# A fused four-stage transformer block: high parts first in the products, and another order of steps

### What is the reference?

```python
# x: (8, 256, 512), float32; one sequence of 256 rows for each core
x = x + ln(attention(ln(x)))          # qkv with bias, rope, 32 heads of 16 on 8 kv heads, causal softmax, dense with bias
x = x + ln(base_and_lora(ln(x)))      # x @ base_W.T, plus the 2 best of 28 experts of rank 8
x = x + ln(taylor_and_ffn(ln(x)))     # 6 orders of a Taylor series over 128 points, plus
                                      # (silu(x @ gate.T) * (x @ up.T)) @ down.T, 1248 wide
x = x + ln(ffn(ln(x)))                # (silu(x1) * x2) @ w3.T + b3, with x1, x2 the halves of x @ w12.T + b12
# ln(v) = (v - mean) / sqrt(var + 1e-5), without scale or shift
```

### What was edited?

A product is no longer four steps of one block of 128 inputs with all three passes. It is still four steps and 12 matmuls, but the first two steps take the high part of the activations only (two blocks each, against the weights' high and low parts: 4 matmuls), and the last two the low part of the activations (two blocks each: 2 matmuls). For kv, q, dense, the gate and up products of the last feed-forward, and the down products other than the narrow one, the wait for the activations' low part moves from the first step to the third, and the first waits for the high part. The steps of ORDER are listed anew. No matmuls over zeros are added ahead of the first product. The list of steps is cut below to its beginning, a stretch around the dense product of tile 1, and its end.

```diff
@@ -67,41 +67,42 @@
 ORDER = """
-stats.0 lntr.0 kv.0 kv.0.1 norm.0 xlo.0 kv.0.2 kv.0.3 xhi.0 q.0 w.0 bias.0 lntr.1 q.0.1 stats.1 w.1 w.2 q.0.2
-norm.1 q.0.3 evac.0 xhi.1 kv.1 bias.0.1 ktr.0 q.1 ropek.0 xlo.1 kv.1.1 rope.0 qlo.0 w.3 w.4 q.1.1 qhi.0 kv.1.2
-kkeep.0 evac.1 qkeep.0 qkeep.0.1 q.1.2 ropek.1 max.0 kv.1.3 qtr.0 w.5 max.1 qtr.0.1 qtr.0.2 scores.0 scores.1
-rope.1 q.1.3 qkeep.0.2 ktr.1 max.2 max.3 probt.0 exp.0 scores.2 exp.1 kkeep.1 probt.1 plo.0 phi.0 max.4
...
-tayin.0.3 phi.20 xhi.0.2 probt.22 exp.22 pv.20 w.13 g.0 w.14 pv.21 tayt.0 plo.19 probt.23 ctx.15 phi.21 pv.22
-pv.23 xlo.0.2 plo.20 g.0.1 ctxtr.1 max.23 exp.23 phi.22 tayd.0 phi.23 dense.1 dense.1.1 dense.1.2 dense.1.3
-ctx.19 tayd.0.1 tayd.0.2 tayd.0.3 tayt.0.1 g.0.2 g.0.3 plo.21 u.0 powers.0 plo.22 lntr.1.1 u.0.1 plo.23 moeh.1
-moeh.1.1 moeh.1.2 hhi.0.1 ctx.23 chi.1 moeh.1.3 w.15 base.1 base.1.1 hlo.0.1 clo.1 base.1.2 bstat.1 w.16
-base.1.3 back.1 moet.1 moed.1 silu.0 u.0.2 u.0.3 norm.1.1 xlo.1.1 xhi.1.1 tayd.0.4 w.17 route.1 tayd.0.5 htr.0
...
-htr.1.2 d.1.7 back.0.2 d.1.8 silu.1.2 hlo.1.5 hhi.1.5 d.1.9 lntr.0.3 g.0.12 w.31 u.0.12 g.0.13 norm.0.3
-bstat.1.2 g.0.14 w.32 g.0.15 xlo.0.3 back.1.2 u.0.13 xhi.0.3 lntr.1.3 u.0.14 norm.1.3 u.0.15 g.1.12 u.1.12
-u.1.13 u.1.14 xhi.1.3 xlo.1.3 silu.0.3 w.33 htr.0.3 g.1.13 hhi.0.6 g.1.14 w.34 g.1.15 hmul.0.3 u.1.15 hlo.0.6
-silu.1.3 hmul.1.3 d.0.12 d.0.13 htr.1.3 d.0.14 d.0.15 hlo.1.6 d.1.12 d.1.13 bstat.0.3 d.1.14 hhi.1.6 fix.0.3
-back.0.3 bstat.1.3 back.1.3 fix.1.3 d.1.15
+stats.0 norm.0 xhi.0 w.0 bias.0 stats.1 w.1 w.2 norm.1 bias.0.1 xlo.0 ropek.0
+lntr.0 rope.0 xlo.1 xhi.1 evac.0 w.3 w.4 qhi.0 qlo.0 kkeep.0 ropek.1 max.0 
+max.1 evac.1 qkeep.0 max.2 qkeep.0.1 w.5 qkeep.0.2 max.3 kv.0 exp.0 
+rope.1 exp.1 kkeep.1 exp.2 plo.0 kv.0.1 q.0 kv.0.2 phi.0 phi.1 exp.3 plo.1 kv.0.3 lntr.1 q.0.1 qhi.1
+qkeep.0.3 q.0.2 q.0.3 ktr.0 max.4 qlo.1 kv.1 kv.1.1 q.1 phi.2 kv.1.2 plo.2 max.5 exp.4
+phi.3 ctx.1 kv.1.3 max.6 exp.5 phi.4 exp.6 qkeep.1 qtr.0 qtr.0.1 qtr.0.2 scores.0 exp.7 plo.3 ktr.1
...
+bstat.0.1 max.21 pv.14 base.0.2 scores.19 exp.19 back.0.1 moet.0 scores.20 fix.0.1 exp.20 plo.19 w.12 phi.19
+phi.20 base.0.3 pv.15 exp.21 norm.0.2 probt.18 max.22 plo.20 moed.0 ctx.15 xlo.0.2 scores.21 exp.22 xhi.0.2 w.13
+scores.22 probt.19 phi.21 pv.16 probt.20 pv.17 scores.23 w.14 max.23 exp.23 plo.21 probt.21 phi.22 pv.18
+lntr.0.2 ctx.19 pv.19 tayin.0 tayin.0.1 tayin.0.2 tayin.0.3 pv.20 w.15 powers.0 probt.22 phi.23 g.0 plo.22
+plo.23 probt.23 ctx.23 hlo.0.1 hhi.0.1 tayt.0 clo.1 pv.21 bstat.1 chi.1 w.16 back.1 pv.22 w.17 hhi.0.2 pv.23
+g.0.1 norm.1.1 ctxtr.1 dense.1 hlo.0.2 xhi.1.1 xlo.1.1 dense.1.1 dense.1.2 route.1 dense.1.3 tayd.0 tayd.0.1
+w.18 g.0.2 fix.1.1 hhi.1 tayt.0.1 g.0.3 tayd.0.2 w.19 tayd.0.3 hlo.1 bstat.1.1 u.0 lntr.1.1 tayd.0.4 silu.0
...
+d.0.6 w.30 g.1.8 u.1.9 hhi.1.4 htr.1.1 d.1.3 htr.0.2 hhi.0.5 d.0.7 hlo.0.5 w.31 silu.1.2 u.1.10 g.1.9 hlo.1.4
+g.1.10 hhi.1.5 bstat.0.2 u.1.11 d.0.8 hmul.1.2 d.0.9 g.1.11 d.1.4 back.0.2 d.1.5 d.1.6 htr.1.2 w.32 hlo.1.5
+norm.0.3 fix.1.2 d.1.7 d.1.8 bstat.1.2 d.1.9 xlo.0.3 lntr.0.3 g.0.12 u.0.12 u.0.13 u.0.14 xhi.0.3 back.1.2
+norm.1.3 g.0.13 g.0.14 xlo.1.3 xhi.1.3 lntr.1.3 w.33 silu.0.3 g.0.15 u.0.15 hmul.0.3 w.34 u.1.12 hhi.0.6 hlo.0.6
+g.1.12 u.1.13 htr.0.3 g.1.13 silu.1.3 hhi.1.6 fix.1.3 hmul.1.3 u.1.14 hlo.1.6 g.1.14 g.1.15 u.1.15 d.0.12 d.0.13
+bstat.0.3 htr.1.3 d.0.14 back.0.3 d.0.15 d.1.12 bstat.1.3 d.1.13 d.1.14 back.1.3 d.1.15 fix.0.3
 """
@@ -249,6 +250,9 @@
 
         PASSES = ((0, 0), (0, 1), (1, 0))
 
+        HALVES = (((0, 0, 0), (0, 0, 1), (1, 0, 0), (1, 0, 1)), ((2, 0, 0), (2, 0, 1), (3, 0, 0), (3, 0, 1)),
+                  ((0, 1, 0), (1, 1, 0)), ((2, 1, 0), (3, 1, 0)))
+
         def split_wait(eng, i):
 
             if i < FIRST_LO:
@@ -283,15 +287,18 @@
             n = 2 * H // per_pair
             return ring[:, (PAIR[name] + k // per_pair) % RING, a, (k % per_pair) * n:(k % per_pair + 1) * n]
 
-        def product(pe, bank, t, name, k, done, per_pair=2, first=True, final=True):
-
-            if k % per_pair == 0:
-                split_wait(pe, PAIR[name] + k // per_pair)
-            for n, (a, b) in enumerate(PASSES):
+        def product(pe, bank, t, name, n, lo_done, count, done, per_pair=2, final=True):
+
+            passes = HALVES[n]
+            for x, (k, a, b) in enumerate(passes):
+                if n < 2 and x == 0 and k % per_pair == 0:
+                    split_wait(pe, PAIR[name] + k // per_pair)
+                if n == 2 and x == 0 and lo_done is not None:
+                    pe.wait_ge(lo_done[t], count)
                 ins = pe.matmul(bank, xT[t][:, a, k * P:(k + 1) * P], weight(name, k, b, per_pair),
-                                start=first and k == 0 and n == 0, stop=final and k == KT - 1 and n == 2,
+                                start=n == 0 and x == 0, stop=final and n == 3 and x == 1,
                                 skip_group_check=True)
-            if k == KT - 1 and done:
+            if n == 3 and done:
                 ins.then_inc(done[t], 1)
 
         def transposes(pe, bank, blocks):
@@ -752,15 +759,17 @@
 
             def kv(t, k):
                 if k == 0:
-                    pe.wait_ge(xlo_done[t], 1)
+                    pe.wait_ge(xhi_done[t], 1)
                 bank = PTb[t][:, 0:2 * KW]
-                product(pe, bank, t, "kv", k, None, per_pair=4, final=False)
+                product(pe, bank, t, "kv", k, xlo_done, 1, None, per_pair=4, final=False)
                 if k == KT - 1:
                     pe.wait_ge(bias_done, 1)
                     bias(bank, bqkv, BKV, kv_done, t)
 
             def q(t, k):
-                product(pe, Ob[t][:, :], t, "q", k, None, final=False)
+                if k == 0:
+                    pe.wait_ge(xhi_done[t], 1)
+                product(pe, Ob[t][:, :], t, "q", k, xlo_done, 1, None, final=False)
                 if k == KT - 1:
                     bias(Ob[t][:, :], bqkv, BQ, q_done, t)
 
@@ -837,8 +846,8 @@
 
             def dense(t, k):
                 if k == 0:
-                    pe.wait_ge(clo_done[t], 1)
-                product(pe, Ob[t][:, :], t, "dense", k, None, final=False)
+                    pe.wait_ge(chi_done[t], 1)
+                product(pe, Ob[t][:, :], t, "dense", k, clo_done, 1, None, final=False)
                 if k == KT - 1:
                     pe.wait_ge(bias_done, 2)
                     bias(Ob[t][:, :], blate, 0, dense_done, t)
@@ -846,10 +855,10 @@
             def moeh(t, k):
                 if k == 0:
                     pe.wait_ge(xlo_done[t], 2)
-                product(pe, Tb[t][:, 0:256], t, "lora_a", k, moeh_done, per_pair=4)
+                product(pe, Tb[t][:, 0:256], t, "lora_a", k, None, 0, moeh_done, per_pair=4)
 
             def base(t, k):
-                product(pe, Ob[t][:, :], t, "base", k, base_done, final=False)
+                product(pe, Ob[t][:, :], t, "base", k, None, 0, base_done, final=False)
 
             def moet(t):
                 pe.wait_ge(hs_ready[t], 1)
@@ -861,6 +870,13 @@
                 for n, (a, b) in enumerate(PASSES):
                     ins = pe.matmul(Ob[t][:, :], hT[t][0:rows_of, a, f * P:(f + 1) * P], weight(name, m, b)[0:rows_of],
                                     start=first and n == 0, stop=final and n == 2, skip_group_check=True)
+                return ins
+
+            def down_half(t, name, n, first, final):
+
+                for x, (f, a, b) in enumerate(HALVES[n]):
+                    ins = pe.matmul(Ob[t][:, :], hT[t][:, a, f * P:(f + 1) * P], weight(name, f, b),
+                                    start=first and x == 0, stop=final and x == 1, skip_group_check=True)
                 return ins
 
             def moed(t):
@@ -873,7 +889,7 @@
             def tayin(t, k):
                 if k == 0:
                     pe.wait_ge(xlo_done[t], 3)
-                product(pe, Tb[t][:, 0:256], t, "up_gate", k, tayin_done, per_pair=4)
+                product(pe, Tb[t][:, 0:256], t, "up_gate", k, None, 0, tayin_done, per_pair=4)
 
             def tayt(t, n):
                 orders = ((0, 1, 2, 3), (4, 5, 6))[n]
@@ -896,14 +912,15 @@
 
                 c, k = n // KT, n % KT
                 if c == 3 and k == 0:
-                    pe.wait_ge(xlo_done[t], 4)
+                    pe.wait_ge(xhi_done[t], 4)
                 if c >= 1 and k == 0:
 
                     pe.wait_ge(hmul_done[t], c)
                 if name == "u" and c == 0 and k == 0:
                     pe.wait_ge(powers_ready[t], NORD)
                 w = 2 * P if c == 2 else H
-                product(pe, banks_of[t][:, 0:w], t, f"{name}{c}", k, done, per_pair=4 if c == 2 else 2)
+                product(pe, banks_of[t][:, 0:w], t, f"{name}{c}", k, xlo_done if c == 3 else None, 4, done,
+                        per_pair=4 if c == 2 else 2)
 
             def htr(t, c):
                 pe.wait_ge(hmul_done[t], c + 1)
@@ -915,10 +932,15 @@
                 c, f = n // KT, n % KT
```

(49 more changed lines are left out.)

### What did one profiled run look like?

The page is one execution under the profiler, slowest core; times in us unless marked ns, Lnnn a source line. Parts: engine busy times, 40 slices in busy tenths (PEclk is TensorE's granted clock), DMA queues, the critical chain, the costliest instruction groups (busy, mean ns, idle before and its releaser), DMA issues.

```text
span 190.6 us, 2696 instructions; the slowest of 8 cores (187.6 to 190.6 us)
## 1 busy us (share of the span) xinstructions
PE 153.7 (81%) x952; PEld 122.2 (64%) x952; DVE 110.5 (58%) x252; ACT 109.4 (57%) x195; POOL 101.0 (53%) x76
## 2 busy tenths in 40 slices
PE   0269995897968696866897899999999997799870
PEld 0167874775857474645665586888788985578650
DVE  1286697899799969995261664531122037724573
ACT  2467799999888478932357637215655243426310
POOL 8779991000039857660562795513797852925511
PEclk9999999699999969988999999999999999999999
DMA  5997173000003643693033345340345652000002
GB/s 154 264 290 195 42 208 124 2 2 3 0 0 101 183 107 110 175 268 112 0 112 113 97 133 206 113 114 0 110 127 203 206 138 99 0 0 0 0 1 109
DMA packets 6208, 20.12 MB, mean 106 GB/s; under 512 B 690, under 2 KB 1074, under 8 KB 6196
## 3 DMA queue, kind: packets, MB, share of 16 engines
q1 hardware_dynamic: 6196, 19.96, 35.2%
HBM read 19.43 MB, written 0.52 MB: 105 GB/s over the span
## 4 chain that ended last, share of the span: by engine, by line
PE 55%; DVE 15%; ACT 13%; POOL 7%; issue 6%; DMA 2%; POOLq 0%; ACTq 0%; DVEq 0%
PE bank L291 32%; PE bank L862 12%; PE bank L299 8%; POOL weights_hi_lo L372 6%; ACT probs L472 5%; DVE bn_stats L552 2%; ACT weights_hi_lo L424 2%; DMA x<-x 2%; DVE minus_max L608 2%; ACT probs_hi L480 2%; DVE xT_hi_lo L569 1%; PE bank L829 1%; ACT qT L463 1%; ACT xT_hi_lo L428 1%; DVE probs_lo L613 1%
## 5 line engine op out<-in xcount | busy, mean ns | idle before, releaser
L372 POOL TENSOR_TENSOR weights_hi_lo<-weights_raw,weights_hi_lo 128x1024 fp32r<-128x1024 f32 (+1 forms) x33 | 77.4, 2359 | 41.0 <-ACT weights_hi_lo L424 40.9
L291 PE MATMUL bank<-weights_hi_lo,xT_hi_lo 128*128 128x512 f32 (+1 forms) x336 | 77.2, 373 | 9.2 <-DVE xT_hi_lo L569 3.1
L291 PEld LDWEIGHTS bank<-weights_hi_lo,xT_hi_lo 128*128 128x128 f32 x336 | 56.6, 196 | 21.4 <-issue 5.3
L424 ACT ACTIVATE weights_hi_lo<-weights_raw 128x1024 fp32r<-128x1024 f32 (+1 forms) x35 | 36.0, 1045 | 13.2 <-PE bank L862 7.0
L862 PE MATMUL bank<-weights_hi_lo,hT_hi_lo 128*128 128x512 f32 (+1 forms) x138 | 37.6, 406 | 1.9 <-DVE hT_hi_lo L688 1.9
L862 PEld LDWEIGHTS bank<-weights_hi_lo,hT_hi_lo 128*128 128x128 f32 (+1 forms) x138 | 25.5, 193 | 8.3 <-DVE hT_hi_lo L688 3.0
L365 POOL TENSOR_TENSOR back_rstd<-back_mean_var,minus_half 128x1 f32<-128x1 f32 x8 | 4.4, 548 | 36.7 <-DVE back_mean_var L554 36.7
L472 ACT ACTIVATE probs<-bank,minus_max 128x128 f32<-128x128 f32 (+1 forms) x64 | 22.8, 454 | 0.1
L688 DVE TENSOR_TENSOR hT_hi_lo<-bank,hT_hi_lo 128x512 fp32r<-128x512 f32 (+3 forms) x14 | 8.2, 594 | 24.6 <-ACT hT_hi_lo L504 23.2
L480 ACT ACTIVATE probs_hi<-bank 128x512 f16<-128x512 f32 x24 | 14.7, 613 | 7.6 <-PE bank L299 6.1
L613 DVE TENSOR_TENSOR probs_lo<-bank,probs_hi 128x512 f16<-128x512 f32 x24 | 16.3, 683 | 2.5 <-ACT probs_hi L480 2.4
(11 more groups left out here) (102 smaller groups left out, 183.7 us busy)
## 6 DMA issues: line engine op xcount, KB each, us to landing
weights_raw<-w SPq DMA_DIRECT2D x34, 512.0 KB, 4.4
x<-x SPq DMA_DIRECT2D x2, 256.0 KB, 4.7
late_rows<-rows SPq DMA_DIRECT2D x1, 512.0 KB, 5.8
out<-x SPq DMA_DIRECT2D x2, 256.0 KB, 2.1
weights_raw<-w SPq DMA_DIRECT2D x1, 256.0 KB, 4.4
constants_f<-cf SPq DMA_DIRECT2D x1, 147.0 KB, 3.1
constants_bf<-cb SPq DMA_DIRECT2D x1, 64.0 KB, 8.2
local_point<-rows SPq DMA_DIRECT2D x1, 64.0 KB, 4.2
```

Source lines behind the costliest of these rows:

```text
L291: ins = pe.matmul(bank, xT[t][:, a, k * P:(k + 1) * P], weight(name, k, b, per_pair), start=first and k == 0 and n == 0, stop=final and k ...
L372: pool.tensor_tensor(ring[:, i % RING, 1, 0:n], raw[:, i % RAW, 0:n], ring[:, i % RING, 0, 0:n].bitcast(F32), ALU.subtract).then_inc(w_lo, 1)
L424: act.activation(ring[:, i % RING, 0, 0:n], raw[:, i % RAW, 0:n], ACT.Copy).then_inc(w_hi, 1)
```

### What were the times without the change?

| | before |
|---|---|
| time, median of 3 runs (lowest to highest) | 192.81 us (192.31 to 193.11) |
| profiled execution: its own time / span in the profile | 192.45 us / 190.6 us |
| TensorE matmul busy (PE) | 153.7 us, 81% |
| VectorE busy (DVE) | 110.5 us, 58% |
| ScalarE busy (ACT) | 109.4 us, 57% |
| GpSimd busy (POOL) | 101.0 us, 53% |
| the chain that ended last: PE / DVE / ACT / POOL | 55% / 15% / 13% / 7% |
| DMA | 20.12 MB, mean 106 GB/s |

### What was expected?

The kernel is bound in turns: VectorE and ScalarE in attention (40 to 80 us), almost all TensorE from about 115 us. Sum: 192.8 - 0.70 - 0.66 - 0.6 = 190.8 us, range 188.2 to 193.8.

### Did it help?

| | before | after |
|---|---|---|
| time, median (lowest to highest) | 192.71 us (192.31 to 193.11) | 187.54 us (186.51 to 187.73) |
| profiled execution: own time / span | 192.45 / 190.6 us | 187.45 / 184.8 us |
| mean granted TensorE clock, lowest to highest of the 8 cores | 0.965 to 0.982 | 0.991 to 0.996 |

A forecast was written before the change was run, and what follows sets the result against it.

The forecast's parts named there:

- the re-sorted list: Middle of the kernel: the new order of steps recovers 0.6 us of the 8.0 us of idle TensorE.
- the two subtractions: Making the activations' low part leaves the path: 0.70 us before tile 1's dense product, 0.66 us before tile 0's last feed-forward.
- buys almost nothing in the down products: Last block's down products: the early start gains almost nothing, since TensorE still has another tile's work beside it.
- The opening: First products: no gain, as the first waits for the weights' low part (11.2 us), after the activations' low part (9.7 us).
- q ends about where it did: Opening: the q product, which the scores wait for, should end at about the same time as before.
- a good microsecond: Opening: the kv product ends this much later, its low part placed behind the second weight pair and the offset (14.41 us).
- The way to the other side: Attention, 40 to 80 us: steps behind unready ones delay it; two microseconds lost against 0.7 gained, 194.3 us; slower 0.22.

The follow-up runs named there:

- The fillers: 21 matmuls over zeros (5, 8 and 8) added to the kernel before in three idle stretches of TensorE, near 30, 65 and 82 us: 189.98 us, ratio 0.988.

### Why the prediction had the direction right and the size too small

**The outcome.** I forecast 190.8 us (188.2 to 193.8), and it is 187.54 us. There are two causes of about the same size. The first is the clock: the new list keeps TensorE at full clock through the middle, where before, in the profiled execution, seven of eight cores spent 10.2 us at half clock. The old list with nothing but 21 matmuls over zeros in TensorE's gaps took 189.98 us against 192.82 us, 2.8 us less, and the new list with the early starts of dense and of the last feed-forward taken back took 190.61 us against 192.81 us. The second is those early starts, which on the new list are worth 190.61 - 187.54 = 3.1 us.

**The step that failed: the sum took off idle time alone.** I took the 8.0 us in which TensorE idled between 40 and 80 us, let the re-sorted list recover 0.6 us of them, added the two subtractions, and left TensorE's busy time as it was. In the profiled executions the median core's idle time fell by 2.0 us (36.8 to 34.8 us) and its busy time by 3.9 us (153.6 to 149.7 us), for the same 952 matmuls. The 2.0 us are what I had summed up, but by luck: with the early starts of dense and of the last feed-forward taken back, the new list idles for 37.8 us, 1.0 us longer than before, where I had it recover 0.6 us, and these early starts then take 3.0 us off, where I had 0.70 + 0.66 = 1.36 us.

The busy time fell because the matmuls no longer ran at half clock. Before, core 4 had gaps of 1.74, 1.94 and 1.85 us near 30, 65 and 82 us; the granted clock then stood at half for 3.4 us each time, and a stretch of base product that took 0.87 us took 1.48 us. After, TensorE was busy for 3.90, 3.06 and 2.61 us of the three stretches of 4 us that had held 2.26, 2.06 and 2.19 us, and no core's clock fell before the tail. The fillers showed that this was cause and not company: they free no wait, they add work, and still the kernel took 2.8 us less. The core that had fallen three times gained 2.9 us, the one that had fallen once 0.1 us. The profile before had it: a clock of 0.91 stood in one of the very rows that I quoted, and core 2, with a clock of 0.982 against 0.972, was 3.0 us ahead of core 4. I read that row for busy time alone.

The Trainium skill, "TensorE: Matmul & The Clock Gate", section "What's actually happening", describes a gate with two states, 1.2 and 2.4 GHz, set by how busy TensorE has recently been. The trace agrees: the granted clock reads 0.50 in rows that lie wholly inside a low stretch and 1.00 in those outside of them, and each of the three falls of core 4 came behind a gap in its matmuls.

**The term that was mis-sized: the two subtractions.** I took 0.70 and 0.66 us off the path, where the low part was made last. On the old list that is about right: high parts first alone took 191.80 us, 1.0 us less, and 0.96 us less where the fillers held the clock. On the new list it is 3.1 us. The 0.72 us ahead of dense of tile 1 and again ahead of the last feed-forward are there. And with the wait put back, dense of tile 0 stood for 1.72 us, where it had not waited before: on the new list VectorE takes steps of attention ahead of that subtraction (the high part was there at 48.3 us, the subtraction began at 49.45 us), and the early start covers this. I treated the early start and the list as two terms that add, but the early start is worth 2.1 us more on the new list than on the old one. That it buys almost nothing in the down products came out nearly so: of the 3.1 us, 0.4 us came between the start of the last feed-forward and its last down product (2.65 us behind at the one, 3.1 us at the other).

**The opening.** That it gains nothing was right: with the low parts back in their old places and the old wait in kv and q the kernel takes 187.47 us, as much as with the change. That q ends about where it did was wrong: its bias matmul starts at 20.4 us instead of 18.3 us. The kv one starts at 16.8 instead of 14.1 us, 2.7 us later and not a good microsecond, and not for the reason that I gave, the later place of the low part: with the low part back in its old place it starts at 16.8 us all the same. It cost nothing that lasts, for the last exponential on core 0 starts at 79.8 us, before at 82.0 us.

**The way to the other side.** That VectorE and ScalarE have little slack in attention was the reason given for a slower kernel. (Its sum was off by 0.2 us: 2 us lost and 0.7 us gained make 194.1 and not 194.3 us.) As changed, the kernel shows no such loss. With every wait put back the new list was indeed slower than before (195.43 us), but by the opening: putting its waits back cost 195.43 - 190.61 = 4.8 us, and the first product began 3.8 us later.

**What stays open.** Of the 5.2 us, the fillers and the early starts on the old list together make 3.8 us. How much of the 1.5 us that are left is the list's use of the early start, and how much is what the fillers themselves cost (the scores that follow the first of them began at 32.16 us instead of 31.57 us), was not separated. Open is also why the same gap is followed by a low clock on one core and not on another.

### What carries over to other kernels?

Look at the granted clock of every core and in fine stretches before you price a change of order: here the falls behind gaps of less than 2 us, in a stage that TensorE doesn't bound, cost 2.8 us or more, and filling the gaps with matmuls over zeros was both a test and a mend. Take the change apart into busy and idle time of the engine, too: the sum of idle time came out right here while its parts were wrong. An early start on half of the data was worth more than the wait that it removed once the list was sorted anew around it, and such a list must not be judged, or kept, without the early start that it was made for.

### What did the runs show that I had not expected?

The cores of one execution differ in what their clock does: before, core 2 fell once in the middle and core 4 three times, with the same instructions. And adding 21 matmuls made the kernel 2.8 us faster, with a busy TensorE time of 154.6 us on its slowest core against 153.7 us: the added matmuls and the full clock nearly cancel in it.
